# Row maxima kept in PSUM, and the out-projection, its addition and the row-sum reciprocal given other places in a half's fourth item

## What was changed

The row maxima (8 numbers on each partition) are written to 8 free columns of the scores' first PSUM bank instead of to SBUF, and read from there. On TensorE, `project(h - 1)` goes from the end of the third item to the fourth, behind `turn_norms`, and `turn_parts` goes ahead of the values' matmuls. On VectorE, `add` goes behind `turned_parts`, and the first two of the four key scalings go ahead of the reciprocal of the row sums.

```diff
+        maxima = s_ps[:, 0, PH * KB:PH * KB + 2 * PH]
...
             def negmax(i):
                 h, t = divmod(i, KT)
                 dve.wait_ge(s["score"], i + 1)
-                dve.tensor_reduce(m.mx, scored.rearrange("p a (l k) -> p l a k", k=KB), AX.X, ALU.max, negate=True)\
+                dve.tensor_reduce(maxima.rearrange("p (l a) -> p l a", a=2), scored.rearrange("p a (l k) -> p l a k", k=KB), AX.X, ALU.max, negate=True)\
                    .then_inc(s["mx"], 1)
...
                 dve.tensor_tensor(m.nm[:, i % 2, :].rearrange("p (j e a) -> p j e a", j=2, e=2),
-                                  m.mx.rearrange("p (j e) a -> p j e a", j=2), rq, ALU.mult).then_inc(s["nm"], 1)
+                                  maxima.rearrange("p (j e a) -> p j e a", j=2, e=2), rq, ALU.mult).then_inc(s["nm"], 1)
...
                 if t == KT - 1 and g is not None:
                     reciprocal_norms(g)
-                if t == KT - 1 and h >= 1:
-                    add(h - 1)
                 for n in units[1:early]:
                     rotary(g, n)
                 if t == KT - 1 and g is not None:
                     turned_parts(g)
+                if t == KT - 1 and h >= 1:
+                    add(h - 1)
+                if t == KT - 1 and g is not None:
+                    scale(g, 0)
+                    scale(g, 1)
                 if item(i):
                     row_sums(i)
                 for n in units[early:]:
                     rotary(g, n)
                 if t == KT - 1 and g is not None:
-                    for pl in range(PH):
-                        scale(g, pl)
+                    scale(g, 2)
+                    scale(g, 3)
...
                 if made and t == KT - 1:
                     turn_norms(g)
+                if t == KT - 1 and h >= 1:
+                    project(h - 1)
+                if made and t == KT - 1:
+                    turn_parts(g)
                 if item(i - 1):
                     values(i - 1, 0)
                     values(i - 1, 1)
                 if made and t < 2:
                     proj(g, 3 * t + 3)
-                if made and t == KT - 1:
-                    turn_parts(g)
                 if made and t < 2:
                     proj(g, 3 * t + 4)
-                if t == 2 and h >= 1:
-                    project(h - 1)
```

More of the change, by code:

```diff
@@ L1951, in build @@
                     m.nrm = sb(inner, "nrm", [P, T])
-                    m.mx = sb(inner, "mx", [P, HL // 4, 2])
                     m.nm = sb(inner, "nm", [P, 2, HL // 2])
```

## What the kernel has to compute

```python
def attn_layer(x, Wqkv, qs, ksc, Wo):          # x has its tokens shifted first; the result is added to x
    qkv = x @ Wqkv
    q, k, v = jnp.split(qkv, 3, -1)            # then split into 16 heads
    q = l2norm(q) * qs
    k = l2norm(k) * ksc
    q = q * cos * scale + rotate_half(q) * sin * scale
    k = k * cos * inv + rotate_half(k) * sin * inv
    out = local_attention(q, k, v)             # windows of 32, each sees itself and the one before
    return out @ Wo

    # inside local_attention
    sim = jnp.einsum('bhwie,bhwje->bhwij', bq, bk2) * QK_SCALE
    sim = jnp.where(mask, -jnp.finfo(sim.dtype).max, sim)
    attn = jax.nn.softmax(sim, -1)
    out = jnp.einsum('bhwij,bhwje->bhwie', attn, bv2)
```

## The kernel as it stood

| | |
|---|---|
| time, median of 3 | 6525.99 us |
| the profiled execution's own time | 6527.21 us |
| its span | 6525.4 us |
| mean granted TensorE clock | 0.887 |
| busy: PE, ACT, DVE, POOL | 81%, 58%, 52%, 32% of the span |
| one half (from the fourth item's scores to the next half's fourth item's scores) | 1504.50 to 1542.44 us: 37.94 us |
| fourth item in it (to the next half's first scores) | 1504.50 to 1517.14 us: 12.64 us |

### One profiled run, no edit

The page is one execution under the profiler, slowest core; times in us unless marked ns, Lnnn a source line. Parts: engine busy times, 40 slices in busy tenths (PEclk is TensorE's granted clock), DMA queues, the critical chain, the costliest instruction groups (busy, mean ns, idle before and its releaser), DMA issues. The chain is left out here.

```text
span 6525.4 us, 133543 instructions
## 1 busy us (share of the span) xinstructions
PE 5282.3 (81%) x49616; PEld 2684.4 (41%) x49616; DVE 3411.1 (52%) x6458; ACT 3770.5 (58%) x10637; POOL 2077.5 (32%) x1681
## 2 busy tenths in 40 slices
PE   7997888888888888788878888888876339989983
PEld 3223444344443444344443444444443115545562
DVE  4225565455645655456545566455546654434432
ACT  3886776377755777367755777467763015545520
POOL 0113443144412444044422444044430024253313
PEclk8999998899989999899989999899988559989996
DMA  0003332132322333133322333033320000000036
GB/s 19 1 1 105 95 100 80 53 101 90 99 63 71 100 95 95 38 98 96 102 73 62 92 99 102 30 105 93 95 86 4 0 32 2 1 3 1 1 106 62
DMA packets 264634, 416.33 MB, mean 64 GB/s; under 512 B 43602, under 2 KB 86121, under 8 KB 262016
## 3 DMA queue, kind: packets, MB, share of 16 engines
q1 hardware_dynamic: 259152, 399.82, 20.2%
q0 software_dynamic: 4784, 7.45, 1.4%
HBM read 53.12 MB, written 11.53 MB: 10 GB/s over the span
## 5 line engine op out<-in xcount | busy, mean ns | idle before, releaser
L822 ACT ACTIVATE pr<-banks,nm,rnl 128x96 f32<-128x96 f32 x3072 | 1276.7, 435 | 45.6 <-DVE nm L668 38.2
L731 POOL TENSOR_TENSOR pr<-pr,ri 128x768 f32<-128x768 f32 x384 | 564.6, 1470 | 1985.2 <-DVE ri L675 1985.2
L864 PE MATMUL banks<-xs,wqkv 128*128 128x512 f32 x1536 | 915.3, 694 | 110.6 <-POOL xs L725 70.9
L663 DVE TENSOR_REDUCE mx<-banks 128x8 f32<-128x768 f32 x384 | 367.7, 957 | 909.6 <-PE banks L931 909.6
L806 ACT ACTIVATE vst<-banks 128x512 f32<-128x512 f32 x384 | 229.4, 597 | 719.3 <-PE banks L874 719.3
L822 ACT ACTIVATION_READ_ACCUMULATOR pr<-banks,nm,rnl 128x1 f32 x3072 | 637.3, 207 | 0.0
L963 PE MATMUL banks<-pt,vb 96*64 96x64 f32 x12288 | 459.4, 230 | 173.7 <-DVE pt L681 173.7
L618 DVE TENSOR_TENSOR t<-banks,rot 128x512 f32<-128x512 f32 x768 | 519.5, 676 | 138.1 <-ACT sqs L793 138.1
L963 PEld LDWEIGHTS banks<-pt,vb 96*64 96x64 f32 x12288 | 405.4, 142 | 420.3 <-DVE pt L681 420.3
L741 POOL TENSOR_TENSOR xq<-xcsd,t 128x512 f32<-128x512 f32 x384 | 488.3, 1272 | 138.6 <-DMA t<-t 137.7
L622 DVE TENSOR_TENSOR xcsd<-banks,rot 128x512 f32<-128x512 f32 x768 | 519.9, 677 | 0.0
(11 more groups left out here) (291 smaller groups left out, 8832.1 us busy)
## 6 DMA issues: line engine op xcount, KB each, us to landing
t<-t SPq DMA_DIRECT2D x1536, 128.0 KB, 2.1
vb<-vst SPq DMA_DIRECT2D x192, 384.0 KB, 4.3
vb<-vst SPq DMA_DIRECT2D x192, 256.0 KB, 3.6
vb<-vst SPq DMA_DIRECT2D x96, 128.0 KB, 5.0
wqkv<-p_Wqkv SPq DMA_DIRECT2D x7, 1536.0 KB, 8.9
wup<-p_wup SPq DMA_DIRECT2D x16, 512.0 KB, 4.3
rot<-c_rot SPq DMA_DIRECT2D x7, 1024.0 KB, 7.7
vb<-vst SPq DMA_DIRECT2D x96, 64.0 KB, 3.8
```

Of the source, the lines that this page charges most:

```text
L663: dve.tensor_reduce(m.mx, scored.rearrange("p a (l k) -> p l a k", k=KB), AX.X, ALU.max, negate=True)\
L731: pool.tensor_tensor(probs, probs, m.ri[:, i % 2, :].unsqueeze(2).to_broadcast([P, 2 * PH, KB]), ALU.mult).then_inc(s["norm"], 1)
L822: last = act.activation(m.pr[:, i % 2, pl, a, :], s_ps[:, a, pl * KB:(pl + 1) * KB], ACT.Exp, bias=m.nm[:, i % 2, 2 * pl + a:2 * pl + a + ...
L864: pe.matmul(ring(g, n), m.wqkv[:, col:col + P], m.xs[:, g // 2 % 2, :], start=True, stop=True)\
```

## Forecast, written ahead of the run

No engine is full; a chain from scores over maxima, exponentials and TensorE's in-order work to the next scores sets the time. 6526 - 160 (out-projection move, net) - 45 (maxima in PSUM) = about 6320 us, range 6230 to 6440.

## Timing with the edit

Faster: a run takes 5.1% less time than it did.

The changed kernel takes 6201.39 us (median of 4 runs, 6185.84 to 6209.09) against 6528.98 us for the kernel before (4 runs): ratio 0.9493, 95% interval 0.947 to 0.9517.

The account below looks back on a forecast made before the run.

Parts of the forecast that it names:

- The out-projection out of the third item: Third item, TensorE: without the out-projection the next scores start about 3.1 us earlier, in 84 halves.
- What the fourth item would give back: Fourth item: grows by only 1 to 1.3 us as it takes the out-projection, leaving about 1.9 us a half.
- Splitting the key scalings around the row sums' reciprocal: Fourth item: VectorE holds scalings back, a 2.31 us TensorE hole; split scalings and the out-projection in holes limit growth.
- The maxima in PSUM: Product of maxima and norms, 384 cases: no longer waits for GpSimd; 45 us counted of 75 us.
- The way to a slower end: Fourth item: square root and values' eviction delay its turn, out-projection lengthens key-scaling chain; about 6610 us; slower: 0.07.

## Looking back

### Why the prediction was too slow

The kernel got 327.6 us faster, from 6528.98 to 6201.39 us, because its third items, with the out-projection gone from their end, lost 308 us and the fourth items gave only 4 of them back. I had forecast 6320 us, 119 us too slow: some 96 us of that are the fourth items, where my sum left out what the move did to TensorE's clock, and 48 us the third items, whose gain I counted too low; other terms took some of it back.

**The out-projection out of the third item: right, and the main cause of the gain.** I read that the third item's exponentials were done about 3 us before the next scores began, because the out-projection and the value projection stood before them on TensorE, and forecast 3.1 us an item, in 84 items 260 us. The median third item, counted from its maxima to the next ones, went from 9.65 to 6.22 us, all 96 together from 909.5 to 601.4 us. With the out-projection alone moved they took 609.9 us, so 300 of the 308 us are its doing. The term was 48 us too small: 3.43 us an item instead of 3.1, in 90 items instead of 84, since the last half of each layer has an out-projection in its third item too.

**What the fourth item would give back: the step that failed.** I wrote that the fourth item would grow by 1 to 1.3 us, 84 to 109 us in all. All 90 together grew by 4 us (1177.0 to 1181.1). What my sum put at nothing was the clock. In all 90 fourth items of the kernel before, the granted TensorE clock stood at half, at 1.2 GHz, for a part of the item. In the one shown it fell after a stretch in which TensorE worked 0.82 of 3.10 us, and the value projection and the next half's projections ran at half clock: 2.07 and 2.37 us in place of 1.12 and 1.88. In the changed kernel, where the out-projection works in that time, the clock stays at 2.4 GHz in all but 18 of 90; with the out-projection alone moved, in all but 43.

The last spread, TensorE's step ahead of the value projection, keeps the two effects apart. Up to it the fourth item did grow, from 6.83 to 8.55 us: 1.72 us, more than the 1 to 1.3 that I forecast. Behind it, up to the next maxima, it shrank from 6.01 us (median item) to 4.36; in those items of the changed kernel in which the clock falls behind the out-projection, this part takes 6.05. So the clock gave back 1.65 us, and the two cancel. That it is the clock, two experiments show. Filling the idle time of the kernel before with small matmuls, and moving nothing, brought 6429.99 us, 109 us less, with 4.37 us behind the last spread, although the fillers themselves held that spread back by 0.70 us. And in the kernel with the out-projection alone moved, fourth items of the same work took 13.52 us at full clock and 15.22 where it fell. Had all fourth items of the changed kernel kept the half clock, the 72 others would have taken about 1.7 us more, 122 us: an estimate from its own two sizes, 12.91 and 14.6 us. 6201 + 122 is 6323 us, near the 6320 that I forecast, but in part by luck: the third items' surplus of 48 us would have stood against a growth of the fourth ones that I had also put too low.

The trace before held this: the clock stood at 0.50 in a stretch of the fourth item, and the value projection took 2.07 us there and 1.02 us in the third item just ahead. I took their durations as given and counted idle time only as room for work. The Trainium skill's page "TensorE: Matmul & The Clock Gate" says in its section "What's actually happening" that the throttled state is the default and that activity releases it; the trace agrees, with 0.50 after the idle stretch and 1.00 with that stretch filled.

**Splitting the key scalings around the row sums' reciprocal: wrong as a reason.** I counted on it to fill the 2.31 us in which TensorE stood idle before the last spread, while VectorE waited for the exponentials' row sums. With the scalings put back behind the reciprocal the changed kernel took 6208.71 us, the same: once the out-projection stands ahead of them, the spreads come after the exponentials are done, and the reciprocal has time to run before the first scaling. Split in the kernel before, alone, they brought the last spread forward by 1.41 us, but the kernel only 53 us, because the clock fell all the same in 89 of 90 fourth items; in the one where it held, the item took 9.78 us instead of 12.78 at the median.

**The maxima in PSUM: right.** I forecast 45 us of the 75 us by which GpSimd's additions had stretched the product. Second items fell by 43 us, and the product takes 166 ns wherever it stands. With that part alone the kernel took 6502.34 us against 6539.35, 37 us less.

**The way to a slower end** exists in part: I had named that ScalarE's square root and its eviction of the values could hold back the fourth item's turn of the probabilities, so that the kernel would become slower. TensorE waited 1.18 us for that eviction before the turn. What this costs was not measured. From the turn on TensorE works nearly without a break up to the spreads, so part of the wait may well lie in the 1.72 us by which the item grew up to its last spread.

The sum with measured terms is 6526 - 308 - 43 + 4 + 12 (first items and layer borders) = 6191 us, against 6195.68 us for the profiled execution; the rest lies ahead of the first of these items and behind the last.

Open: why the clock still falls in 18 fourth items of the changed kernel (6 of them each layer's first, where there is no out-projection to move), why it held in one of 90 with the scalings alone split, and which of the remaining moves (the parts' transposition ahead of the values, the addition behind the parts' copy) took the 25 items from half clock. None of this was tried.

### What to carry to other kernels

When work is moved into an engine's idle time, look at the granted clock right behind that idle time before pricing the move: here TensorE's hole cost the hole and about 1.7 us behind it (6.01 or 6.05 us in place of 4.36). A cheap test prices that by itself: fill the hole with matmuls into a bank that is overwritten next, move nothing, and see what the time does; what the fillers themselves delay, here 0.70 us an item, counts against it. And an operand read at a point where GpSimd is busy is worth a place in PSUM if the other one must come from SBUF: the product went from 366 to 166 ns on no more than a change of address.

### What the runs showed of the hardware that I had not expected

- Useless matmuls made the kernel faster by 1.7%: 2,340 more matmul passes on TensorE (51,956 against 49,616), 109 us less time.
- Shortening one hole need not save the clock: with the scalings split, in the item shown TensorE worked 1.96 of 2.60 us in the stretch where it had worked 0.82 of 3.10, and the clock still fell, as in 89 of 90 items; the four projection passes behind it took 3.62 us, where the kernel before's took 2.37.
- The clock can depend on the half: with the out-projection alone moved, nearly every second fourth item fell to half clock, at the same work in each.
- A small VectorE product with one input in PSUM costs no more than one with both in SBUF undisturbed: 166 against 168 ns at the median.
